# Roots of the table stage on GpSimd, list steps packed closer, and two pieces of layer 2 moved off VectorE

## The chip, the cores and the metric

The kernel runs on one core of one Trainium2 chip. The metric is device time in microseconds; the median of three runs of the kernel before is 4984.45 us (4982.64 to 4987.95).

## What is computed

A graph of 12500 nodes with 256 features and 212500 edges (100000 drawn pairs in both directions and a self loop each, sorted by destination) passes two graph-attention layers and then a feed-forward part with two of eight experts. The reference, cut:

```python
def gat_conv(x, src, dst, W, att_src, att_dst, bias, n_nodes):   # 4 heads of 64
    h = (x @ W).reshape(n_nodes, 4, 64)
    a_src = (h * att_src).sum(-1)
    a_dst = (h * att_dst).sum(-1)
    alpha = leaky_relu(a_src[src] + a_dst[dst])
    m = segment_max(alpha, dst)
    e = exp(alpha - m[dst])
    denom = segment_sum(e, dst)
    w = e / clip(denom, 1e-16)[dst]
    out = segment_sum(w[:, :, None] * h[src], dst)
    return out.reshape(n_nodes, 256) + bias

edges = stack([src, dst]) + self loops
x = x + gat2(relu(gat1(layernorm(x))))     # both with a bias of 256
x = x + ffn(layernorm(x))                  # router, top 2 experts, gelu, layer norm
```

The weights w of a node add up to 1, so a bias added to every h gives the same as a bias added to the sum.

## The kernel before

**Table stage.** The 12500 rows are taken in 20 groups (NT) of five columns of 125 rows. For each group SyncE loads x (four buffers), VectorE takes the statistics of each row (stat, moments), writes minus the mean (centres, which raises x_mean) and works out one over the root of the variance in twelve small steps (root_step, raising x_root). ScalarE centres each column (raising x_norm), TensorE turns it (turn_x) and multiplies it with the extended weights wext[0] of 264 columns (256 features, 4 source and 4 destination logits), and ScalarE scales the product by the root while it copies it to hout (h_copied). SyncE stores the group into the first table. The x tiles, the copies and the edge lists lie over the three G buffers.

Between the groups VectorE works on the edge lists in 30 steps (list_step): it drops a duplicate self edge of each node by packing 1700 words a row, on 125 rows. The number of steps done after group g is 2g+1, the last in group 15. SyncE stores the lists after group LIST_AT = 16 and reads samples of them back (load_starts); VectorE turns the samples into the first nodes of the blocks (list_starts, in its group 18), TensorE spreads them ahead of column 95 (STARTS_AT), and choose picks the path with the blocks. move_rows moves 125 partitions as 112 and 13; the loads and stores of the edge lists are one transfer of 125 each.

**Two layers.** The edges are cut into NC = 108 blocks of up to 1920 edges (15 columns, T, of 128). For each block GpSimd issues 15 indirect gathers of table rows into one of three G buffers (gather); it may start block b when main_done says that TensorE is done with block b-3. VectorE builds one-hot matrices of the destinations for the next block, scans for the segment maximum (TensorE and VectorE carry it over the partitions), forms the logits, and multiplies the rows by their weights (L1523, eight instructions, raising prod_ok). TensorE sums by one-hot products into p_acc. The block before is finished in between: own_step and quotient divide by the denominator and add bias and, in layer 2, the residual (L1379 adds the bias to the residual xres, L1391 scales and adds, four instructions).

In layer 1 ScalarE applies the relu, TensorE turns the result (turn) and multiplies with wext[1] (project), and the rows go to the second table. In layer 2 VectorE also normalises each row of the block before: nine norm steps stand between the products of the block, and norm_apply (L1399, L1400) copies the mask of owned rows and writes xn2 = (x1 - mean) * root. That raises feat_ok; TensorE's turn of the next block waits for it, SyncE stores x1, xn2 and the turned rows. Each engine runs its own program; the order is written out by hand and the loops of the layers are unrolled by six blocks, with three blocks written out ahead and three behind. ScalarE's order in a block is: hT of two blocks back, turned one-hots, own_exp of the block before, exponentials, turned one-hots, the widening copy (L970).

## Time and profile before

| | |
|---|---|
| median of three runs | 4984.45 us |
| profiled execution | 4993.79 us, span 4991.9 us |
| PE busy | 3744.9 us (75%) |
| DVE busy | 3985.4 us (80%) |
| ACT busy | 1614.7 us (32%) |
| POOL busy | 3082.8 us (62%) |
| mean granted TensorE clock | 0.800 |
| DMA | 629.75 MB, 126 GB/s |

PE is TensorE, PEld its weight loads, DVE VectorE, ACT ScalarE, POOL GpSimd, SP SyncE. A share of busy time is an average over stages with different limits, so the stages are looked at apart below. A time counts from the start of the span. In a timeline row the brackets hold the idle time of the engine ahead of the instruction and what ended it; "issue" is time in which the profile shows nothing waited for. Idle time of an engine that is not the bottleneck costs nothing.

### The profile page before, as it was taken

The page shows a single profiled execution, that of the slowest core. Times are in us where ns is not written, and L with a number is a line of the kernel's source. Part 1 is how long each engine was busy: PE and PEld are TensorE (multiplying, and loading weights), DVE is VectorE, ACT ScalarE, POOL GpSimd, SP SyncE. Part 2 cuts the span into 40 slices and gives each one's busy share as a digit, 9 for nine tenths or more (in the row PEclk, how much of TensorE's full clock was granted, in tenths as well). Part 3 has the DMA queues.
Part 4 walks back from the last instruction along what each step waited for, and adds up shares of the span by engine and source line. Part 5 has one row for each costly group of instructions (what it writes and reads, how often), then busy time and mean ns, then how long its engine had stood idle before and what let it go on. Part 6 is the DMA issues. An engine that isn't in the chain of part 4 may idle for free.

```text
span 4991.9 us, 103646 instructions
## 1 busy us (share of the span) xinstructions
PE 3744.9 (75%) x26265; PEld 2950.3 (59%) x26265; DVE 3985.4 (80%) x19447; ACT 1614.7 (32%) x3330; POOL 3082.8 (62%) x3252
## 2 busy tenths in 40 slices
PE   6577777777777777775777777777677777779999
PEld 5455555555555555554555555555555555569998
DVE  7577777777777777776888888888888888967777
ACT  5433333333333333332222222222222222234444
POOL 0377777777777777766777777777777777600000
PEclk9788888888888888886777777777777677789999
DMA  5444444444444444444555555555555555533332
GB/s 172 123 124 124 123 124 122 125 124 122 124 124 122 124 124 123 124 111 112 141 146 138 139 141 139 142 138 142 138 140 140 134 141 139 135 91 85 96 94 75
DMA packets 400115, 629.75 MB, mean 126 GB/s; under 512 B 132895, under 2 KB 290065, under 8 KB 399757
## 3 DMA queue, kind: packets, MB, share of 16 engines
q0 software_dynamic: 155520, 438.15, 33.8%
q1 hardware_dynamic: 244253, 188.51, 13.5%
q14 instruction: 307, 2.51, 0.2%
q8 instruction: 35, 0.57, 0.0%
HBM read 541.28 MB, written 85.22 MB: 126 GB/s over the span
## 4 chain that ended last, share of the span: by engine, by line
DVE 25%; PE 22%; issue 22%; POOL 20%; DMA 7%; ACT 3%; DVEq 1%; SPq 0%; ACTq 0%; POOLq 0%
POOL G L632 20%; PE p_acc L791 7%; DMA G<-table,src_w 6%; PE p_acc L879 3%; PE p_st L875 3%; DVE G L1523 2%; DVE onehot_b L1321 2%; ACT hs L1002 2%; DVE x L1391 2%; DVE rs L1305 2%; PE p_st L718 2%; PE p_rows L758 2%; PE p_xt L879 1%; PE p_h L879 1%; DVE rB L1414 1%
## 5 line engine op out<-in xcount | busy, mean ns | idle before, releaser
L632 POOL DMA_INDIRECT G<-table,src_w x3240 | 3081.2, 951 | 1270.8 <-issue 1115.9
L791 PE MATMUL p_acc<-G,onehot 128*128 128x265 f32 x6480 | 2098.5, 485 | 161.2 <-DVE G L1523 159.1
L791 PEld LDWEIGHTS p_acc<-G,onehot 128*128 128x128 f32 x6480 | 1527.7, 245 | 518.4 <-DVE G L1523 163.5
L1523 DVE TENSOR_TENSOR G<-G,p_h 128x512 f32<-128x512 f32 x1728 | 1049.9, 645 | 16.7 <-DVE x L1391 10.9
L1321 DVE TENSOR_SCALAR onehot_b<-node_iota_b,dloc 128x128 bf16<-128x128 bf16 x3240 | 724.4, 270 | 0.1
L985 ACT COPY hT<-p_xt 128x256 f32<-128x256 f32 x216 | 80.4, 372 | 1870.3 <-PE p_xt L742 1870.3
L718 PE MATMUL p_st<-ident_b,onehot_b 128*128 128x128 bf16 x3240 | 313.2, 251 | 469.7 <-DVE onehot_b L1321 469.6
L718 PEld LDWEIGHTS p_st<-ident_b,onehot_b 128*128 128x128 bf16 x3240 | 224.4, 112 | 582.4 <-issue 319.3
L961 ACT COPY onehotT<-p_st 128x1024 bf16<-128x1024 bf16 (+1 forms) x432 | 412.0, 954 | 376.4 <-PE p_st L718 369.5
L729 PE MATMUL p_expand<-parts_q,onehotT 128*128 128x8 bf16 x9720 | 327.6, 169 | 249.1 <-ACT onehotT L961 248.8
L729 PEld LDWEIGHTS p_expand<-parts_q,onehotT 128*128 128x128 bf16 x9720 | 303.6, 103 | 273.2 <-ACT onehotT L961 268.3
L970 ACT CAST onehot<-onehot_b 128x1920 fp32r<-128x1920 bf16 x216 | 384.7, 1781 | 0.0
L1417 DVE COPY vF<-G 128x60 f32<-128x60 f32 x216 | 46.9, 217 | 422.0 <-DMA G<-table,src_w 371.2
L1002 ACT ACTIVATE hs<-hself,self_s 128x64 f32<-128x64 f32 x864 | 230.0, 336 | 33.4 <-ACT self_s L998 20.0
L994 ACT COPY hout<-p_h 128x264 f32<-128x264 f32 x108 | 40.8, 378 | 611.7 <-PE p_h L751 611.7
L758 PE MATMUL p_rows<-ident,rF 128*4 128x128 f32 x216 | 59.5, 276 | 226.1 <-DVEq L1432 225.5
L758 PEld LDWEIGHTS p_rows<-ident,rF 128*4 128x4 f32 x216 | 17.7, 82 | 305.9 <-DVEq L1432 304.6
L1723 DVE TENSOR_TENSOR hid_lo<-G,hid_hi 128x500 fp32r<-128x500 f32 x200 | 131.2, 677 | 68.7 <-ACT hid_hi L1071 58.2
L1374 DVE SCALAR_TENSOR_TENSOR num<-hs,p_acc 128x256 f32<-128x256 f32 x216 | 91.0, 421 | 104.7 <-ACT hs L1002 104.6
L1085 ACT ACTIVATE G<-p_st,eb 128x500 f32<-128x500 f32 x100 | 67.8, 678 | 279.6 <-PE p_st L875 273.9
L1413 DVE TENSOR_TENSOR_SCAN rF<-penF,vF 128x64 f32<-128x64 f32 x432 | 122.5, 284 | 0.1
L1391 DVE SCALAR_TENSOR_TENSOR x<-num,self_s,xres 128x64 f32<-128x64 f32 x432 | 94.8, 281 | 34.1 <-DVE xres L1379 34.1
(284 smaller groups left out, 6197.8 us busy)
## 6 DMA issues: line engine op xcount, KB each, us to landing
G<-table,src_w POOLq DMA_INDIRECT x3240
hself<-table SPq DMA_DIRECT2D x216, 132.0 KB, 2.2
table<-hout SPq DMA_DIRECT2D x108, 132.0 KB, 1.9
x_d<-x SPq DMA_DIRECT2D x108, 128.0 KB, 2.6
xn_d<-xn SPq DMA_DIRECT2D x108, 128.0 KB, 3.0
xT_d<-hT SPq DMA_DIRECT2D x108, 128.0 KB
xres<-in_x SPq DMA_DIRECT2D x107, 128.0 KB, 2.5
G<-xT_d SPq DMA_DIRECT2D x25, 500.0 KB, 6.6
```

Source lines behind the costliest of these rows:

```text
L632: pool.indirect_dma_start(out=G[r][:, t, 0:HWX], out_offset=None, in_=tables[l], in_offset=bass.IndirectOffsetOnAxis(ap=src_w[q][:, t:t + ...
L718: m = pe.transpose(bankt[:, (t - lo) * P:(t - lo + 1) * P], onehot_b[q][:, t, :], ident_b[:])
L729: m = pe.matmul(p_expand[:, t * 8:t * 8 + 8], onehotT[:, t, :], parts_q[q][:, k, :], start=(k == 0), stop=(k == 2))
L758: m = pe.transpose(p_rows[0:HEADS, i * P:(i + 1) * P], a, ident[:])
L791: m = pe.matmul(p_acc[q][:, 0:GW], onehot[q][:, t, :], G[r][:, t, :], start=(t == 0), stop=(t == T - 1))
L879: return pe.matmul(obank[j][0:NBLK, 0:D], h[:, n, j * NBLK:(j + 1) * NBLK], w[:, n // FT, n % FT, :], start=first, stop=last)
L961: nc.scalar.copy(onehotT[:, lo:hi, :], p_stb[(gi + q * (NGROUPS_ST % 2)) % 2][:, 0:(hi - lo) * P].rearrange("p (t n) -> p t n", n=P)).then ...
L970: nc.scalar.copy(onehot_r[q], onehot_b[q][:]).then_inc(s["wide_ok"], 1)
L1002: m = nc.scalar.activation(hs[:, h * C:(h + 1) * C], hself[r][:, h * C:(h + 1) * C], ACT.Copy, scale=self_s[:, 3, h:h + 1])
L1321: m = vec.tensor_scalar(onehot_b[q][:, t, :], node_iota_b[:, :], dloc[:, t:t + 1], None, ALU.is_equal)
L1391: m = vec.scalar_tensor_tensor(res[:, hc], num[:, hc], self_s[:, 4, h:h + 1], more[:, hc], ALU.mult, ALU.add)
L1523: vec.tensor_tensor(hv, hv, p_weight[:, t0:t1, :].unsqueeze(3).to_broadcast([P, t1 - t0, HEADS, C]), ALU.mult).then_inc(s["prod_ok"], 1)
```

## The change

1. **Roots.** root_step is gone from VectorE. GpSimd takes x_mean, adds epsilon, raises to the power -0.5 (tensor_tensor with a tile neg_half), does one Newton step in four instructions and raises x_root: six dependent instructions on 125x5 a group. VectorE waits for x_root g ahead of the moments of group g+1; the wait for h_copied goes to GpSimd.
2. **Lists.** The number of steps done after group g is 5g//2 + 2, all 30 in group 12. The lists are stored after group 12 (LIST_AT), the samples read after 13, list_starts stands in VectorE's group 16, TensorE spreads ahead of column 90 (STARTS_AT = 18). Loads and stores of the lists go through move_rows.
3. **Bias of layer 2.** project gets a third product, ones (one row) by shift2 (one row of 264: the bias and eight zeros), so the second table holds h plus bias; the addition in quotient goes.
4. **Row scaling of layer 2.** VectorE makes minus the root (the seed MINUS_RSQRT flips the sign), raises norm_ok, and waits for feat_ok of the block before ahead of its next moments. ScalarE (normed, at the end of its block) copies the mask, writes h1 = mean - x1, then xn2 = h1 times minus the root, raising feat_ok.

```diff
@@ SyncE
-                sp.dma_start(dst_i[:, 0:EC], dst.rearrange("(p k) -> p k", p=ER)).then_inc(s_dst, 16)
-                sp.dma_start(src_i, src.rearrange("(p k) -> p k", p=ER)).then_inc(s_dst, 16)
-                sp.wait_ge(s_edge, 1)
+                move_rows(sp, dst_i[:, 0:EC], dst.rearrange("(p k) -> p k", p=ER), s_dst)
+                move_rows(sp, src_i, src.rearrange("(p k) -> p k", p=ER), s_dst)
+                sp.wait_ge(s_edge, 2)
...
+                sp.wait_ge(s_edge, 2)
+                sp.dma_start(shift2[:, 0:D], b2.rearrange("(a n) -> a n", a=1)).then_inc(s_late, 16)
...
-                    sp.dma_start(dpad[bass.ds(OV + 1, M)].rearrange("(p k) -> p k", p=ER), new_dst).then_inc(s_pad, 16)
-                    sp.dma_start(spad[bass.ds(OV, M)].rearrange("(p k) -> p k", p=ER), new_src).then_inc(s_pad, 16)
+                    move_rows(sp, dpad[bass.ds(OV + 1, M)].rearrange("(p k) -> p k", p=ER), new_dst, s_pad)
+                    move_rows(sp, spad[bass.ds(OV, M)].rearrange("(p k) -> p k", p=ER), new_src, s_pad)
@@ GpSimd
+            ch = Chain(pool, pool_s)
+            gp = nc.gpsimd
+            ch.link(gp.memset(neg_half[:], -0.5))
+            for g in range(NT):
+                q = g % 2
+                v, y, t = rs[:, 1, :], rs[:, 3 * q, :], rs[:, 2, :]
+                pool.wait_ge(x_mean, g + 1)
+                if g >= 2:
+                    pool.wait_ge(h_copied, (g - 1) * TB)
+                ch.link(gp.tensor_scalar(v, tab_mv[q][:, :, 1], 1.0, LN_EPS, ALU.mult, ALU.add))
+                ch.link(gp.tensor_tensor(y, v, neg_half[:], ALU.pow))
+                ch.link(gp.tensor_tensor(t, y, y, ALU.mult))
+                ch.link(gp.tensor_tensor(t, t, v, ALU.mult))
+                ch.link(gp.tensor_scalar(t, t, -0.5, 1.5, ALU.mult, ALU.add))
+                gp.tensor_tensor(y, y, t, ALU.mult).then_inc(x_root, 1)
@@ TensorE, project
-                            m = pe.matmul(p_h[:, 0:HWX], hT[q][:, t, :], wext[1][:, t, :], start=(t == 0), stop=(t == KT - 1))
-                        m.then_inc(s["hh_done"], 1)
+                            pe.matmul(p_h[:, 0:HWX], hT[q][:, t, :], wext[1][:, t, :], start=(t == 0), stop=False)
+                        pe.matmul(p_h[:, 0:HWX], ones[:, :], shift2[:, :], start=False, stop=True).then_inc(s["hh_done"], 1)
@@ ScalarE
+                    def normed(b, q, s=s):
+
+                        act.wait_ge(s["norm_ok"], b + 1)
+                        nc.scalar.copy(owned[q][:], chunk_base[:, 1, bass.ds(b, 1)])
+                        ch.link(nc.scalar.activation(h1[:], x1[q][:], ACT.Identity, bias=mv_p[:, 0, 0:1], scale=-1.0))
+                        nc.scalar.activation(xn2[q][:], h1[:], ACT.Copy, scale=rs_p[:, 0, 0:1]).then_inc(s["feat_ok"], 1)
...
-                        if l == 0 and not first:
-                            features(b - 1, *before)
+                        if not first:
+                            if l == 0:
+                                features(b - 1, *before)
+                            else:
+                                normed(b - 1, 1 - q)
@@ VectorE, table stage
             for g in range(NT):
-                q = g % 2
-                if g >= 2:
-                    dve.wait_ge(h_copied, (g - 1) * TB)
-                for i in range(12):
-                    if i % 3 == 0 and g < NT - 1:
-                        m = stat(g + 1, i // 3)
-                    ch.after(c)
-                    c = root_step(i, q)
-                ch.after(c)
-                dve.sem_inc(x_root, 1)
                 if g < NT - 1:
-                    done = ch.do(stat(g + 1, TB - 1))
+                    for j in range(TB):
+                        m = stat(g + 1, j)
+                    done = ch.do(m)
                     if g >= 1:
                         dve.wait_ge(x_norm, g * TB)
+                        dve.wait_ge(x_root, g)
                     c = moments(g + 1, done)
                     centres(g + 1, c)
-                while g >= 1 and listed < min(LIST_STEPS, 2 * g + 1):
+                while g >= 1 and listed < min(LIST_STEPS, (5 * g) // 2 + 2):
@@ VectorE, layer 2
-                            c2 = ch.do(vec.tensor_tensor(xres[q][:], xres[q][:], bias[1][:], ALU.add))
...
-                            ch.after(c2)
...
-                    def norm_apply(b, q, s=s):
-                        vec.tensor_copy(owned[q][:], chunk_base[:, 1, bass.ds(b, 1)])
-                        vec.tensor_scalar(xn2[q][:], x1[q][:], mv_p[:, 0, 0:1], rs_p[:, 0, 0:1], ALU.subtract, ALU.mult).then_inc(s["feat_ok"], 1)
+                    def own_norm(i, b, q, s=s):
+                        if i == 0 and not (isinstance(b, int) and b == 0):
+                            dve.wait_ge(s["feat_ok"], b)
+                        return norm_step(i, x1[q][:], P, MINUS_RSQRT)
...
-                            norm_apply(b - 1, p)
+                            ch.after(own_norm(8, b - 1, p))
+                            dve.sem_inc(s["norm_ok"], 1)
```

Before, VectorE's instructions for one group of the table stage begin like this (BN_STATS are the statistics of the next group, the rs rows the root):

```order
L1221 BN_STATS tab_stats<-G 125x6 [waits x_ok3,h_copied,dve_chain]
L1232 TENSOR_SCALAR rs<-mv 125x5 [waits dve_chain]
L1234 TENSOR_SCALAR rs_i<-rs 125x5 [waits dve_chain]
L1236 TENSOR_SCALAR rs<-rs_i 125x5 [waits dve_chain]
L1221 BN_STATS tab_stats<-G 125x6
L1238 TENSOR_TENSOR rs<-rs 125x5 [waits dve_chain]
L1240 SCALAR_TENSOR_TENSOR rs<-rs 125x5 [waits dve_chain]
L1241 SCALAR_TENSOR_TENSOR rs<-rs 125x5 [waits dve_chain]
L1221 BN_STATS tab_stats<-G 125x6
L1238 TENSOR_TENSOR rs<-rs 125x5 [waits dve_chain]
L1240 SCALAR_TENSOR_TENSOR rs<-rs 125x5 [waits dve_chain]
L1241 SCALAR_TENSOR_TENSOR rs<-rs 125x5 [waits dve_chain]
```

A whole group of the changed kernel, its list steps (L1211, L1213, on xng) among it:

```order
L1255 BN_STATS stats<-G 125x6 [waits x_ok0,dve_chain]
L1255 BN_STATS stats<-G 125x6 x4
L1260 BN_AGGR mv<-stats 125x2 [waits dve_chain,x_root,x_norm]
L1260 BN_AGGR mv<-stats 125x2 x4
L1265 TENSOR_SCALAR tab_centre<-mv 125x5 [waits dve_chain]
L1211 TENSOR_TENSOR xng<-G,sub_base 125x1700
L1213 SCALAR_TENSOR_TENSOR xng<-G,xng 125x1700 [waits dve_chain]
```

The rows of the root are gone, the statistics stand together, and the moments wait for x_root.

Before, ScalarE's row in layer 2 between the exponentials of a block and the first turned one-hots of the next:

```order
L1017 ACTIVATE p_h<-logit 128x60
L957 REGISTER_ALU
L961 COPY onehotT<-p_st 128x896 [waits st_done_l1]
L965 ISA
L970 CAST onehot<-onehot_b 128x1920 [waits main_done_l1,onehot_done_l1]
L982 ISA [waits ft_done_l1]
L985 COPY hT<-p_xt 128x256 [waits stored2_l1_0]
```

The same place in the changed kernel (h is h1, ISA and REGISTER_ALU rows are waits and addresses):

```order
L1047 ACTIVATE p_h<-logit 128x60
L980 REGISTER_ALU
L984 COPY onehotT<-p_st 128x896 [waits st_done_l1]
L988 ISA
L993 CAST onehot<-onehot_b 128x1920 [waits main_done_l1,onehot_done_l1]
L1022 ISA [waits norm_ok_l1]
L1022 COPY owned<-chunk_base 128x1
L1023 ACTIVATE h<-x,mv 128x256
L68 REGISTER_ALU
L1024 ACTIVATE xn<-h,rs 128x256 [waits act_chain]
L1005 ISA [waits ft_done_l1]
L1008 COPY hT<-p_xt 128x256 [waits stored2_l1_0]
```

Behind the widening copy (L970, now L993) stand the copy of the mask, the two passes and, ahead of them, the wait for norm_ok; the wait for ft_done and hT come behind.

Before, the end of VectorE's block in layer 2 (L1523 is the last product, L1305 to L1307 the last Newton step, L1417 the next block's first copy):

```order
L1523 TENSOR_TENSOR G<-G,p_h 128x256
L67 REGISTER_ALU
L1305 TENSOR_SCALAR rs<-rs 128x1 [waits dve_agg_chain]
L67 REGISTER_ALU
L1306 TENSOR_SCALAR rs<-rs 128x1 [waits dve_agg_chain]
L67 REGISTER_ALU
L1307 TENSOR_SCALAR rs<-rs 128x1 [waits dve_agg_chain]
L67 REGISTER_ALU
L1399 ISA [waits dve_agg_chain]
L1399 COPY owned<-chunk_base 128x1
L1400 TENSOR_SCALAR xn<-x,mv,rs 128x256
L1417 COPY vF<-G 128x4x15 [waits gathered_l1_1]
```

And in the changed kernel (L1535 the product, L1318 to L1320 the Newton step, L1429 the copy):

```order
L1535 TENSOR_TENSOR G<-G,p_h 128x256
L68 REGISTER_ALU
L1318 TENSOR_SCALAR rs<-rs 128x1 [waits dve_agg_chain]
L68 REGISTER_ALU
L1319 TENSOR_SCALAR rs<-rs 128x1 [waits dve_agg_chain]
L68 REGISTER_ALU
L1320 TENSOR_SCALAR rs<-rs 128x1 [waits dve_agg_chain]
L68 REGISTER_ALU
L1429 COPY vF<-G 128x4x15 [waits dve_agg_chain,gathered_l1_1]
```

The copy of the mask and the scaling of xn are gone from between the Newton step and the next block.

## Rows read from the trace of the kernel before

**Rows 1.** The windows view, layers 1 and 2: stretch, its length, engines' busy time, clock, DMA.

```profile
200.07:2233.00 2032.93, 1498.63 (x10949) 1135.45 (x10950) 1529.96 (x7932) 655.68 (x1384) 1538.42 (x1620) 0.81 0.47 123
2265.90:4375.00 2109.10, 1516.33 (x10974) 1178.25 (x10974) 1835.20 (x9768) 574.38 (x1181) 1542.80 (x1620) 0.73 0.53 139
```

**Rows 2.** VectorE's timeline, start and length, first and last block of each layer.

```profile
220.56 0.21 DVE L1417 COPY vF<-G 128x60 f32<-128x60 f32 x1 [13.79 <-DMA G<-table,src_w]
...
2233.52 0.21 DVE L1417 COPY vF<-G 128x60 f32<-128x60 f32 x1 [3.35 <-DMA G<-table,src_w]
...
2286.23 0.21 DVE L1417 COPY vF<-G 128x60 f32<-128x60 f32 x1 [13.36 <-DMA G<-table,src_w]
...
4367.77 0.21 DVE L1417 COPY vF<-G 128x60 f32<-128x60 f32 x1
```

**Rows 3.** VectorE's timeline, layer 2, two rounds of the loop of six blocks.

```profile
3048.83 0.21 DVE L1417 COPY vF<-G 128x60 f32<-128x60 f32 x1 [2.78 <-issue]
...
3165.05 0.27 DVE L1417 COPY vF<-G 128x60 f32<-128x60 f32 x1 [2.99 <-issue]
```

**Rows 4.** VectorE's timeline, table stage: statistics of groups, and the last list step.

```profile
12.36 1.73 DVE L1221 BATCH_NORM_STATS2 stats<-G 125x6 f32<-125x256 f32 x5
...
14.68 0.42 DVE L1221 BATCH_NORM_STATS2 tab_stats<-G 125x6 f32<-125x256 f32 x1
...
30.18 0.43 DVE L1221 BATCH_NORM_STATS2 stats<-G 125x6 f32<-125x256 f32 x1 [10.96 <-DMA G<-in_x]
...
148.51 3.52 DVE L1207 TENSOR_TENSOR_SCAN xng<-G 125x1616 f32<-125x1616 f32 x1
...
156.44 0.43 DVE L1221 BATCH_NORM_STATS2 stats<-G 125x6 f32<-125x256 f32 x1
...
160.97 0.43 DVE L1221 BATCH_NORM_STATS2 tab_stats<-G 125x6 f32<-125x256 f32 x1
```

**Rows 5.** VectorE's timeline, table stage, the start of list_starts.

```profile
181.23 0.06 DVE L1127 MEMSET firsts<- 1x1 f32 x1 [15.64 <-DMA firsts<-dpad]
```

**Rows 6.** ScalarE's timeline, table stage: scaled columns, nine apart, and the last.

```profile
161.22 0.48 ACT L946 ACTIVATE hout<-p_expand,rs 125x264 f32<-125x264 f32 x1
...
172.01 0.48 ACT L946 ACTIVATE hout<-p_h,rs 125x264 f32<-125x264 f32 x1
...
193.94 0.48 ACT L946 ACTIVATE hout<-p_expand,rs 125x264 f32<-125x264 f32 x1 [0.41 <-PE p_expand L694]
```

**Rows 7.** GpSimd's timeline: a small instruction, and the first gather.

```profile
1.62 0.13 POOL L606 IOTA row_iota<- 128x1 f32 x1
...
200.07 1.10 POOL L632 DMA_INDIRECT G<-table,src_w  x1 [197.76 <-issue]
```

**Rows 8.** VectorE's timeline, one block of layer 2.

```profile
3017.86 0.17 DVE L1376 RECIPROCAL self_s<-self_s 128x4 f32<-128x4 f32 x1
...
3018.66 0.87 DVE L1391 SCALAR_TENSOR_TENSOR x<-num,self_s,xres 128x64 f32<-128x64 f32 x4 [0.32 <-DVE xres L1379]
...
3026.64 0.21 DVE L1307 TENSOR_SCALAR rs<-rs 128x1 f32<-128x1 f32 x1
...
3027.38 0.21 DVE L1417 COPY vF<-G 128x60 f32<-128x60 f32 x1
```

**Rows 9.** VectorE's timeline, the same division in a block of layer 1.

```profile
1039.47 0.17 DVE L1376 RECIPROCAL self_s<-self_s 128x4 f32<-128x4 f32 x1
1039.79 0.87 DVE L1391 SCALAR_TENSOR_TENSOR num<-num,self_s,bias 128x64 f32<-128x64 f32 x4
```

**Rows 10.** ScalarE's timeline, layer 2, its first instruction of a block.

```profile
3012.89 0.37 ACT L985 COPY hT<-p_xt 128x256 f32<-128x256 f32 x1 [11.80 <-PE p_xt L742]
```

**Rows 11.** Groups of instructions, TensorE: busy time, mean ns, idle before.

```profile
L751 PE MATMUL p_h<-wext,hT 128*128 128x264 f32 x432 | 115.8, 391 | 0.5 <-ACT hT L985 0.5
```

**Rows 12.** The windows view, table stage: two stretches while the lists are stored.

```profile
168.00:170.00 2.00, 2.00 (x12) 1.54 (x11) 0.00 (x0) 1.86 (x6) 0.00 (x0) 1.00 0.84 264
...
174.00:176.00 2.00, 0.00 (x0) 0.00 (x0) 0.00 (x0) 0.00 (x0) 0.00 (x0) 0.50 0.32 133
```

More of the change, by code:

```diff
@@ L47 @@
 RSQRT_MAGIC = float(0x5F3759DF)
+MINUS_RSQRT = RSQRT_MAGIC - float(1 << 31)
 TOP_K = 2
-STARTS_AT = 19
-LIST_AT = 16
+STARTS_AT = 18
+LIST_AT = 12
 class Chain:
```

41 lines of the change are left out of this document (16 added, 25 removed).

## The prediction

> **What bounds the kernel now.** I read the time by stage first [rows 1, 2], then the path of one block, then the table stage. The profiled execution took 4993.79 us (span 4991.9), 9.3 us above the median of 4984.45 us; the terms are taken from it, and their sum is taken off the median.
>
> Four stages follow each other: the table stage (0 to about 200 us), layer 1 (to 2233), layer 2 (2266 to 4385) and the feed-forward part. In layer 1 GpSimd issues one gather after another: 1620 in 2033 us, 1.254 us each, 18.81 us for the 15 of a block. VectorE is busy only 1530 us of it and waits 3.35 us for the gathered rows at a block's start [rows 1, 2]. So layer 1 runs at GpSimd's rate. Layer 2 has the same 1620 gathers, but from the first block's start on VectorE to the last's it takes 2081.5 us against 2013.0 us [rows 2], and VectorE is busy 1835 us. Six blocks of its loop take 116.22 us, 3.0 us of that an issue gap at the jump back [rows 3]; 90 gathers at 1.254 us would take 112.9. So VectorE sets layer 2's time, by 3.3 us in six blocks.
>
> In the table stage VectorE works without a gap until the lists are done at 152.03 us; a group costs 4.53 us without list work [rows 4]. Then everything stands for 15.64 us until the stored lists come back [rows 5], and the last column is scaled at 194.4 us, 5.7 us ahead of the first gather [rows 6, 7].
>
> **Layer 2.** Three things leave VectorE in each block. (a) The bias addition: in layer 2 the reciprocal starts at 3017.86 and the scaling at 3018.66, 0.80 us; in layer 1, which has no such addition, 0.32 us [rows 8, 9]. Gain 0.48 us. (b) The copy of owned and the row scaling: last Newton step at 3026.64, next block at 3027.38, 0.74 us [rows 8]; with only the 0.21 us step, its chain wait and two increments left I put 0.32. Gain 0.42 us. Together 0.90 us a block, 5.4 us in six: VectorE alone would need 110.8 us, below the gathers' 112.9 with 2.1 us to spare. Thus layer 2 becomes like layer 1, and the gain ends at GpSimd: 2081.5 - 2013.0 = 68.5 us at most. Its gathers are a little longer in layer 2 (1542.8 against 1538.4 us, more DMA traffic beside them) [rows 1], which takes 4.4 us: **64 us**. The 3.0 us issue gap stays, but three G buffers carry it, as in layer 1. What is late next is GpSimd.
>
> What is added there: ScalarE gets a small copy and two passes over 128x256. A copy of that size takes 0.37 us and a pass with a bias may take 0.5, so about 1.1 us. They stand behind the widening copy, where ScalarE is idle 11.8 us in each block [rows 10]. ScalarE now waits there for norm_ok, given at the end of VectorE's block. Behind it stand the copy of hT and the first turned one-hots, which wait for TensorE, which itself is held until VectorE's carries, about 3 us into the next block. So 1.1 us is covered by 3 us; SyncE's stores of x1 and xn, behind feat_ok, come 1 us later and have a whole block. VectorE's added wait for feat_ok ahead of the next moments asks for a pass that ended a dozen us before. If the cover failed fully, 1.1 us a block would come back; 0.35 us of it is spare, and 0.75 x 108 = 81 us would be more than the 64.
>
> **Layer 1.** TensorE gets one product of 264 columns with one row of weights a block; the neighbour of that width takes 0.391 us [rows 11]. It stands ahead of the next one-hots, on an engine that is ahead of the gathers by VectorE's 3.35 us wait [rows 2]. Cost nothing in the steady blocks; at the layer's end two of them are on the path: 0.8 us.
>
> **Table stage.** VectorE loses the twelve root steps. Statistics, moments and centres alone take 2.3 us a group, from 12.36 to 14.68 [rows 4]; I take 2.4. The list work is the same: from 30.18 to 152.03 are 121.85 us for 15 groups at 4.53, which leaves 53.9 us for the 30 steps. They now end in group 12 instead of 15.
> Start: group 1 waited until 30.18 for x [rows 4], since the edge lists go as 125 rows. Such a transfer has a DMA share of 0.32 and 133 GB/s, transfers in 112 and 13 have up to 0.84 and 264 GB/s [rows 12]. Up to the third part of x some 4.1 MB are wanted; at 200 GB/s that is 21 us, I take 22. Bounds: 30.2 (no gain) and 17 (264 GB/s).
> List phase: 12 x 2.4 + 53.9 = 82.7 us, plus 3 us (0.25 a group, an estimate for roots and lists in each other's way): 22 + 86 = 108 us. ScalarE's group 12 is done at about that time.
> Rest: ScalarE alone takes 10.8 us for nine columns, 1.20 each [rows 6]; seven groups are 35 columns, 42 us: 150 us. The lists, stored in group 12 and spread over the engines, have three groups (18 us) before list_starts asks for them; the stop of 15.64 us was that wait. SyncE's load_starts now waits for them with the last two loads of x and a table store queued behind it, which are wanted about two groups later. I add 4 us for what of this shows. VectorE's added wait for x_root ahead of the moments asks for the root of two groups back, GpSimd's for h_copied for a group two back: both long there. Table end 154.4 instead of 194.4: **40 us**. Bounds: 100 columns at 1.20 behind 22 us, 142 (gain 52); and a gain of 20 if the roots are slow.
>
> The roots are now six dependent GpSimd instructions on 125x5. The trace has none like it: the nearest row is a small iota of 0.13 us, the longest the first gather at 1.10 us [rows 7]; with a hop between two of at most the 0.30 us that separate gathers (1.254 less 0.950 busy [rows 1]), and at least 0.07, a group's root costs between 6 x 0.2 = 1.2 and 6 x 1.4 = 8.4 us; I take 3 us, nearer the small ones, as the tiles are small. A value under 6.0 us a group is hidden, since the centres are given a group ahead; at 8.4 GpSimd bounds the stage: 20 x 8.4 + 20 = 188 us, gain 6. The pow inside may be longer than its neighbours; that is within these bounds.
> In the list phase both engines read SBUF. The Trainium skill, "SBUF — State Buffer", section "SBUF: two separate sides", says a VectorE instruction with two SBUF inputs and a GpSimd one that reads SBUF exclude each other for a whole instruction. By it a root step could stand behind a list step for its whole length; no row of this kernel shows it, as GpSimd reads nothing in this stage.
>
> Sum: 64 + 40 - 1 = 103 us; 4984.45 - 103 = **4881 us**.
>
> **Rivals.**
> B, layer 2 keeps a bound on VectorE: the freed time is smaller (0.4 us a block, if (b) frees only sequencer time) or waits for ScalarE's hs grow. Then six blocks take 113.8 us and the gain is 18 x 2.4 = 43; with the table's 40: 4902. For it: the spare of 2.1 us in six blocks is thin. Against: both pieces stand bare in VectorE's timeline.
> C, the roots bound the table stage: root steps alternate with list steps (each waits for one of 53.9/30 = 1.8 us, then goes), so that with the last three in a row it is ready 6 to 7 us after the centres and holds up ScalarE, and outside the lists the six steps alone take near 7. A group takes 7.5 us throughout: end at 22 + 20 x 7.5 = 172, gain 22, total 4899.
> The skill's rule on the port is one way to C.
> D, slower: the GpSimd chain takes over 12.1 us a group (six at 2.0), above the 8.4 bound from the rows. The stage then ends after 22 + 20 x 12.1 = 264, 69 us late, and eats layer 2's 64. At 13 us a group: 4984 + 88 - 63 = 5009. Against: nothing in the trace on GpSimd lasts 2 us.
> E, ScalarE's added passes come on the path fully (1.1 us a block): layer 2 loses 81 - 64 = 17, the table gives 40: 4984 - 22 = 4962.
> F, better: table at its 142 bound and no late transfer, gain 52 + 64 - 1: 4869.
>
> **How the numbers follow.** Chances: forecast 0.56, B 0.13, C 0.15, F 0.09, D 0.03, E 0.03, no change 0.01. The forecast's own spread is 4870 to 4893; with F below and B and C above I give 4860 to 4920. Faster by over 0.2% (10 us, about what a measurement here tells from none) 0.95, within 0.02, slower 0.03.
>
> **What would show it.** In the changed profile: VectorE's first copy of a block in layer 2 waits for the gather by 0.2 to 1 us in most blocks, and from first to last block are about 2017 us; GpSimd's wait for p_acc in layer 2 is gone but for the 0.30 gaps; layer 1 unchanged at 18.81 us a block; first gather near 160 us; ScalarE's wait for the root under 1 us in late groups; no 15 us wait for firsts. Wrong would be: GpSimd steps over 1 us each, VectorE's list steps stretched beyond 1.8 us on average, layer 2 at 19 us a block, or the third part of x landing at 30 us again.

## The result

The changed kernel takes **4894.51 us** (median of four, 4891.44 to 4898.31) against 4983.55 us (4982.51 to 4987.95): a ratio of 0.982, 95% interval 0.9803 to 0.9837. That is 89 us faster; forecast were 103 us, and 4881 us. The profiled executions are 4898.31 us (span 4896.5) after and 4993.79 us before, 95.5 us apart. First the stages, by the same marks as in [rows 1, 2]. The windows view of the changed kernel, columns as in [rows 1]; the stretches are the table stage up to the first gather, the first block's gathers, layer 1, layer 2 and the rest:

```profile
0.00:157.47 157.47, 131.72 (x627) 97.42 (x627) 106.40 (x314) 115.81 (x307) 79.06 (x135) 0.98 0.68 197
157.47:178.10 20.63, 3.46 (x60) 2.79 (x60) 4.50 (x29) 3.61 (x3) 15.76 (x17) 0.50 0.42 113
178.10:2189.00 2010.90, 1555.25 (x11104) 1159.71 (x11104) 1517.67 (x7905) 652.74 (x1382) 1520.71 (x1604) 0.82 0.46 124
2242.33:4290.00 2047.67, 1508.31 (x10950) 1170.95 (x10950) 1771.59 (x9454) 689.81 (x1501) 1526.24 (x1604) 0.74 0.53 142
4290.00:4896.50 606.50, 566.19 (x3612) 516.17 (x3612) 455.98 (x1096) 265.34 (x440) 0.00 (x0) 0.96 0.37 90
```

VectorE's timeline of the changed kernel, the first copy of a block: the first block of each layer, the last of layer 2 (number 107), and three around a jump back of its loop:

```profile
178.10 0.21 DVE L1429 COPY vF<-G 128x60 f32<-128x60 f32 x1 [13.81 <-DMA G<-table,src_w]
...
2242.33 0.21 DVE L1429 COPY vF<-G 128x60 f32<-128x60 f32 x1 [13.37 <-DMA G<-table,src_w]
...
2642.20 0.21 DVE L1429 COPY vF<-G 128x60 f32<-128x60 f32 x1 [3.46 <-issue]
2661.82 0.21 DVE L1429 COPY vF<-G 128x60 f32<-128x60 f32 x1 [0.24 <-DVE rs L1320]
...
2755.71 0.21 DVE L1429 COPY vF<-G 128x60 f32<-128x60 f32 x1 [3.67 <-issue]
...
4270.20 0.21 DVE L1429 COPY vF<-G 128x60 f32<-128x60 f32 x1 [0.24 <-DVE rs L1320]
```

| stretch | before | after | gain | forecast |
|---|---|---|---|---|
| start to vF(0) of layer 1 | 220.56 | 178.10 | 42.5 | 40 |
| layer 1, first to last vF | 2013.0 | 2010.9 | 2.1 | 0 |
| to vF(0) of layer 2 | 52.7 | 53.3 | -0.6 | -1 |
| layer 2, vF(0) to vF(107) | 2081.5 | 2027.9 | 53.6 | 64 |
| rest, to the span's end | 624.1 | 626.3 | -2.2 | 0 |

Six blocks of layer 2 now take 113.51 us (2642.20 to 2755.71), where [rows 3] had 116.22 and 90 gathers alone need 112.9. VectorE's waits in layer 2 of the changed kernel (line waited for: total us, times, longest):

```profile
DVE num L1387 <- ACT hs L1032: 61.0, 104, 0.9
DVE vF L1429 <- issue: 60.4, 16, 4.3
DVE vF L1429 <- DVE rs L1320: 20.2, 79, 0.4
...
DVE vF L1429 <- DMA G<-table,src_w: 9.9, 10, 2.2
DVE pen L1348 <- issue: 7.2, 17, 0.4
```

The rows are those from 2290 us on, 105 blocks. The first copy waits for the gather in 10 of them only. In 79 it waits about 0.24 us for VectorE's own last Newton step, behind which norm_ok is given, and at the 16 jumps it waits 3.8 us on average for nothing that the profile shows. A line outside this cut, dloc L1330 <- issue, adds 4.8 us in 17 times.

In the table stage the third part of x lands at 22.48 instead of 30.18 [rows 4], the last list step starts at 102.89 instead of 148.51, list_starts at 124.72 no longer waits for firsts [rows 5], and the first gather stands at 157.47 instead of 200.07 [rows 7]. VectorE's timeline of the changed kernel, and behind it GpSimd's first gather:

```profile
22.48 1.74 DVE L1255 BATCH_NORM_STATS2 stats<-G 125x6 f32<-125x256 f32 x5 [5.17 <-DMA G<-in_x]
...
102.89 3.52 DVE L1241 TENSOR_TENSOR_SCAN xng<-G 125x1616 f32<-125x1616 f32 x1
...
120.62 1.73 DVE L1255 BATCH_NORM_STATS2 tab_stats<-G 125x6 f32<-125x256 f32 x5 [3.12 <-DMA G<-in_x]
124.72 0.06 DVE L1161 MEMSET firsts<- 1x1 f32 x1
...
157.47 1.22 POOL L654 DMA_INDIRECT G<-table,src_w  x1 [15.37 <-issue]
```

### The profile page after: what moved, and what is told of

It reads as the page before. It is cut to its first block, busy times and chain, and to the rows that moved or that the text cites. A ratio compares the mean times of both kernels' runs of the same rounds, so it can differ in the third digit from the quotient of the medians.

```text
span 4896.5 us, 104082 instructions
## 1 busy us (share of the span) xinstructions
PE 3787.3 (77%) x26481; PEld 2962.9 (61%) x26481; DVE 3874.4 (79%) x18883; ACT 1736.2 (35%) x3654; POOL 3157.2 (64%) x3374
## 4 chain that ended last, share of the span: by engine, by line
PE 24%; POOL 24%; issue 22%; DVE 20%; DMA 7%; ACT 3%; DVEq 1%; SPq 0%; ACTq 0%; POOLq 0%
POOL G L654 24%; PE p_acc L814 8%; DMA G<-table,src_w 6%; PE p_acc L902 3%; PE p_st L898 3%; DVE G L1535 2%; ACT hs L1032 2%; DVE onehot_b L1334 2%; DVE x L1402 2%; PE p_rows L781 2%; PE p_h L902 1%; PE p_xt L902 1%; PE p_st L741 1%; DVE rs L1318 1%; PE p_rows L898 1%
## 5 line engine op out<-in xcount | busy, mean ns | idle before, releaser
L1535 DVE TENSOR_TENSOR G<-G,p_h 128x512 f32<-128x512 f32 x1728 | 1049.9, 646 | 16.8 <-DVE x L1402 13.6
L1429 DVE COPY vF<-G 128x60 f32<-128x60 f32 x216 | 49.1, 227 | 450.4 <-DMA G<-table,src_w 369.9
L993 ACT CAST onehot<-onehot_b 128x1920 fp32r<-128x1920 bf16 x216 | 384.7, 1781 | 0.0
L1022 ACT COPY owned<-chunk_base 128x1 f32 (+1 forms) x108 | 20.7, 191 | 679.4 <-DVEq L1543 674.3
```

What stands on the lines that cost most here:

```text
L993: nc.scalar.copy(onehot_r[q], onehot_b[q][:]).then_inc(s["wide_ok"], 1)
L1535: vec.tensor_tensor(hv, hv, p_weight[:, t0:t1, :].unsqueeze(3).to_broadcast([P, t1 - t0, HEADS, C]), ALU.mult).then_inc(s["prod_ok"], 1)
```

## The experiments

Each run was timed in rounds against the kernel before. The table gives the median, the ratio to before with its interval, and from the trace the first gather and layer 2 from vF(0) to vF(107), all us.

| run | median | ratio (95%) | first gather | layer 2 |
|---|---|---|---|---|
| after | 4894.5 | 0.982 (0.9803 to 0.9837) | 157.5 | 2027.9 |
| table_only | 4949.5 | 0.993 (0.9915 to 0.9945) | 157.3 | 2078.3 |
| bias_on_vector | 4935.2 | 0.9897 (0.9881 to 0.9912) | | 2066.3 |
| scaling_on_vector | 4906.0 | 0.9841 (0.9826 to 0.9856) | | 2037.6 |
| late_signal | 4884.5 | 0.9799 (0.9786 to 0.9813) | 156.2 | 2015.3 |
| moved_by_8 | 4890.3 | 0.9812 (0.9797 to 0.9827) | 156.8 | 2023.7 |
| moved_by_24 | 4884.4 | 0.9804 (0.9789 to 0.9819) | 157.5 | 2015.5 |
| lists_112_alone | 4970.3 | 0.997 (0.996 to 0.9981) | 186.6 | 2072.3 |
| roots_on_vector | 4912.8 | 0.9856 (0.9839 to 0.9872) | 181.2 | 2018.3 |
| lists_125 | 4911.6 | 0.9852 (0.9836 to 0.9869) | 171.4 | 2030.2 |
| two_more_newton | 4914.2 | 0.9859 (0.9843 to 0.9876) | 175.9 | 2025.9 |
| late_lists | 4880.1 | 0.9797 (0.9783 to 0.981) | 150.1 | 2016.2 |
| late_lists_12 | 4881.1 | 0.9795 (0.9781 to 0.9808) | 152.7 | 2016.5 |

**table_only.** Layer 2 as it was; the table stage as changed.

```diff
-                        pe.matmul(p_h[:, 0:HWX], ones[:, :], shift2[:, :], start=False, stop=True).then_inc(s["hh_done"], 1)
+                        m.then_inc(s["hh_done"], 1)
...
+                            c2 = ch.do(vec.tensor_tensor(xres[q][:], xres[q][:], bias[1][:], ALU.add))
...
-                                normed(b - 1, 1 - q)
...
-                            dve.sem_inc(s["norm_ok"], 1)
+                            norm_apply(b - 1, p)
```

> The changed kernel with layer 2 as it was (bias addition, copy of owned and row scaling on VectorE again, no bias product). Theory 1 (the two gains are independent, each in its own stage): the table stage ends near 157 us as in the changed kernel (a gain of 42.6), layer 2 takes the 2081.5 us of before, and the total is 4983.6 - 43 + 1 = 4941 us (ratio 0.9915). Rival (a part of layer 2's 53.6 us came with the earlier table or another state of the DMA queues): the total lies below 4930 and vF(0) to vF(107) of layer 2 is under 2070 us.

The first gather is at 157.33 and layer 2 takes 2078.3 us: the two gains stand apart, as theory 1 has it. The total is 8.5 us above its 4941. By medians the table stage seems worth 36 us (4985.6 to 4949.5), while the first gather comes 42.7 us earlier. Before's layer 2 in its profiled execution was 2081.5 us; lists_112_alone, with the same layer 2 code at the same place in VectorE's program, shows 2072.3. Its median of 4970.3 plus the 13.5 us by which its first gather is earlier gives 4983.8, the median of before. So the execution from which the forecast took its terms, 10.2 us above its median, was probably a long one in layer 2, by some 9 us. The 6 us that table_only lacks then lie in its layer 2, 6.0 us longer than in lists_112_alone; why it is longer was not tried.

**bias_on_vector and scaling_on_vector.** Each gives one half of the layer 2 work back to VectorE. The first makes the first two of the edits just shown, the bias:

```diff
-                        pe.matmul(p_h[:, 0:HWX], ones[:, :], shift2[:, :], start=False, stop=True).then_inc(s["hh_done"], 1)
...
+                            c2 = ch.do(vec.tensor_tensor(xres[q][:], xres[q][:], bias[1][:], ALU.add))
```

The second makes the others, the copy of owned and the row scaling:

```diff
-                                normed(b - 1, 1 - q)
...
+                            norm_apply(b - 1, p)
```

> The changed kernel with layer 2's bias added by VectorE again (0.48 us a block), row scaling still on ScalarE. Theory 1 (VectorE and GpSimd are about equal in the changed kernel, gathers 112.9 us in six blocks, VectorE then 116.2 - 6 x 0.29 = 114.5): layer 2 is bound by VectorE at 114.4 us in six blocks, near 2050 us from first to last block, total 4894.5 + 22 to 26 = 4917 to 4921. Rival 2 (VectorE still sets all of layer 2, no floor by the gathers): the whole 0.48 x 107 = 51 us come back, total 4946. Rival 3 (the gain came from the row scaling alone, with the bias addition hidden by the wait for ScalarE's hs ahead of it): no loss, 4895.

> The changed kernel with the copy of owned and the row scaling on VectorE again, bias by TensorE. Measured in the changed kernel, these two cost VectorE 0.29 us a block more than their replacement. Theory 1 (VectorE 116.2 - 6 x 0.48 = 113.3 us in six blocks against 112.9 of the gathers): layer 2 near 2035 us, total 4894.5 + 5 to 12 = 4900 to 4906. Rival 2 (VectorE still sets all of it): 0.29 x 107 = 31 us, total 4926. Rival 3 (ScalarE's added passes cost as much as they free): 4895 or below, and VectorE's wait for hs is shorter than the 61.7 us of the changed kernel.

The bias addition back costs 38.4 us of layer 2 (2027.9 to 2066.3) and 41 us of the total, between theory 1's 24 and rival 2's 51. The scaling back costs 9.7 us and 11.5, inside theory 1's 5 to 12. Seen from table_only the scaling alone brings 12.0 us (2078.3 to 2066.3), the bias alone 40.7 (2078.3 to 2037.6), both 50.4: nearly a sum. One difference between these runs is in no edit: the changed kernel's issue gaps on pen and dloc, 12.0 us, are in none of the other three. So each price holds an unknown part from the place of the loop, which a later pair of runs puts at up to 12 us; against moved_by_24, which has none of these gaps either, the bias costs 50.8 us, rival 2's 51, and the scaling 22.1. In each comparison the bias is the larger part. VectorE was therefore still the bound through most of the gain, and the floor of the gathers took little. GpSimd's waits in layer 2 (2290 to 4250 us) agree; first of table_only, then of bias_on_vector, then of the changed kernel:

```profile
POOL G L654 <- PE p_acc L814: 56.4, 27, 4.7
```
```profile
POOL G L654 <- PE p_acc L814: 52.7, 42, 4.5
```
```profile
POOL G L654 <- PE p_acc L814: 14.8, 37, 1.9
```

A gather's usual gap is 0.3 us, so 37 waits of that are 11 of the 14.8 us. Where the scaling's worth went is in VectorE's rows. The 0.29 us a block that its timeline gives back (0.74 before, 3003.87 to 3004.32 = 0.45 after) is 31 us in 107 blocks. But at the jumps nothing is gained: their issue gaps grow from 46.4 us in table_only (16 times, longest 3.3) to 61.0 us in bias_on_vector (17 times, 4.3), and from the last Newton step to the next first copy a jump takes 3.78 us on average in the one and 3.80 in the other. That leaves 26 us in the other 90 blocks, and 12 were measured: the waits for hs, p_acc, the gather and p_rows and those between VectorE's own steps grow by 1 to 3 us each, some 13 us together.

**late_signal.** norm_ok for a block is given behind the first two copies of the next one.

```diff
                         ch.after(c)
+                        if l == 1 and later and not (isinstance(b, int) and b == 1):
+                            dve.sem_inc(s["norm_ok"], 1)
                         c = scans()
...
-                            ch.after(own_norm(8, b - 1, p))
-                            dve.sem_inc(s["norm_ok"], 1)
+                            c = own_norm(8, b - 1, p)
+                            if not more:
+                                ch.after(c)
+                                dve.sem_inc(s["norm_ok"], 1)
```

> The changed kernel, but VectorE gives norm_ok for a block only behind the first two copies of the next block, so that it no longer waits 0.24 us for its last Newton step ahead of them. Theory 1 (VectorE is still a bound of layer 2 beside the gathers, which then wait for p_acc): the 0.24 us wait that 79 blocks show goes, GpSimd's 15.5 us of waiting for p_acc shrink, layer 2 falls from 2027.9 to about 2017 us, total 4894.5 - 7 to 12 = 4883 to 4888. Rival 2 (the gathers alone hold layer 2, 4 to 15 us above layer 1 because each is longer beside the added traffic): no change, 4894, and the first copy's wait for the gather grows by what is saved. Rival 3 (ScalarE's two passes, now 0.5 us later, push its copies of the turned one-hots onto the path): 5 to 20 us slower.

10 us less, 4884.5, and layer 2 at 2015.3 us: what theory 1 says. The wait for rs is gone and the first copy waits for the gather in 39 blocks. But the gaps on pen and dloc are gone too, and the next two runs show that the lower time alone doesn't prove theory 1.

**moved_by_8 and moved_by_24.** The table runs below were made first. Among them roots_on_vector has layer 2's code unchanged, with all its 0.24 us waits, and still took 2018.3 us. So a fourth theory came up: the place of VectorE's loop in the program. The second run has 24 in the place of 8.

```diff
             link(vec.memset(carF[:, 0:1], -BIG))
+            for _ in range(8):
+                link(vec.memset(carF[:, 0:1], -BIG))
```

> The changed kernel with 8 more tiny memsets on VectorE ahead of layer 1 (about 0.1 us each with the chain wait), which move everything behind them by 8 instructions and change nothing else. In the run with the roots on VectorE, layer 2's code is the same and yet took 2018.3 us instead of 2027.9, with issue gaps of 59.5 us instead of 72.4 (the gaps on pen and dloc, 12 us, missing). Theory 4 (where VectorE's loop lies in the program sets the issue gaps behind its jump): layer 2 moves by several us with no change to its work, its gaps on pen and dloc (17 times each in the changed kernel) go or others come, and layer 2 comes out near 2018 or near 2028 according to them. Rival (the 9.6 us came from something that the roots on VectorE change, as GpSimd's program or the stages' timing): layer 2 stays at 2026 to 2030 and the gaps as they were; total 4895 plus 1.

> The same with 24 memsets: a second place for the loop. Theory 4: the issue gaps of VectorE in layer 2 differ from those of the changed kernel (72.4 us) or of the move by 8, and layer 2's time follows them, between 2015 and 2032 us. Rival: 2026 to 2030 us again with the same gaps; total 4895 plus 2 to 3.

Moved by 24 instructions, and with no other difference, layer 2 takes 2015.5 us instead of 2027.9 and the kernel 4884.4 us; moved by 8 it is 2023.7 and 4890.3. How much of that is more than scatter the table runs show: lists_125 and two_more_newton leave VectorE's loop where the changed kernel has it, show the same gaps on pen and dloc and take 2030.2 and 2025.9 us. So 12.4 us is well outside the scatter of one place and 4.2 us hardly is; in device time the slowest run of moved_by_24 (4889.33) is below the fastest of the changed kernel (4891.44), though the intervals of their ratios overlap, and the runs of moved_by_8 are not separated. The issue gaps moved in both, as theory 4 has it, but moved_by_8 came near neither 2018 nor 2028. VectorE's waits in layer 2 of moved_by_24:

```profile
DVE vF L1431 <- issue: 58.1, 16, 4.1
DVE vF L1431 <- DVE rs L1322: 19.9, 78, 0.3
DVE vF L1431 <- DMA G<-table,src_w: 8.7, 11, 2.7
DVE G L1537 <- issue: 3.8, 19, 0.2
DVE alpha L1473 <- issue: 3.8, 14, 0.3
```

The gaps on pen and dloc (12.0 us) are gone (in moved_by_8 as well), others of 7.6 us have come, and those at the jump are 2.3 us less; the 0.24 us waits are all there. GpSimd then never waits longer than its own gap for p_acc:

```profile
POOL G L654 <- issue: 459.6, 1509, 0.3
POOL G L654 <- PE p_acc L814: 8.5, 28, 0.3
```

Where the 12.4 us lie: the gathers themselves, from layer 2's first to its last, take 2037.97 us in the changed kernel (2221.99 to 4259.96) and 2033.05 in moved_by_24 (2221.08 to 4254.13), 4.9 us; the other 7.5 us are VectorE's lag, since vF(107) starts 10.24 us after the last gather in the one and 2.75 in the other. The sum of the gaps does not order all the runs (65.0 us with 2023.7, 66.8 with 2015.5), so how much a gap costs depends on where it falls, and that stays open. As late_signal also moves the code, its 10 us may be its wait, its place, or both: moved_by_24 reaches the same with the wait kept.

**lists_112_alone, roots_on_vector and lists_125.** The three parts of the table stage: the transfers, the schedule of the lists, the roots.

lists_112_alone is the kernel before with this edit, for dst_i and src_i and for the two stores, and lists_125 is the changed kernel with the same undone:

```diff
-                sp.dma_start(dst_i[:, 0:EC], dst.rearrange("(p k) -> p k", p=ER)).then_inc(s_dst, 16)
+                move_rows(sp, dst_i[:, 0:EC], dst.rearrange("(p k) -> p k", p=ER), s_dst)
...
-                    sp.dma_start(spad[bass.ds(OV, M)].rearrange("(p k) -> p k", p=ER), new_src).then_inc(s_pad, 16)
+                    move_rows(sp, spad[bass.ds(OV, M)].rearrange("(p k) -> p k", p=ER), new_src, s_pad)
```

roots_on_vector is the changed kernel with GpSimd's chain out and before's twelve root steps in:

```diff
-                ch.link(gp.tensor_scalar(v, tab_mv[q][:, :, 1], 1.0, LN_EPS, ALU.mult, ALU.add))
-                ch.link(gp.tensor_tensor(y, v, neg_half[:], ALU.pow))
...
+                for i in range(12):
+                    if i % 3 == 0 and g < NT - 1:
+                        m = stat(g + 1, i // 3)
+                    ch.after(c)
+                    c = root_step(i, q)
```

> The kernel before with the list transfers alone as 112 and 13 rows. Theory 1: the third part of x lands near 22.5 instead of 30.2 us, VectorE's unbroken work ends 7.7 us earlier, the wait for firsts stays near 13 to 16 us since everything moves together, total 4985 - 8 to 10 = 4975 to 4977. Rival (the 15.64 us wait is the time that the 125-row stores take, so it shrinks too): total 4968 or below. Rival 3: no change, 4983 to 4986.

> The changed kernel with the roots computed by VectorE again, but the list steps two to three a group, the lists stored after group 12 and moved as 112 and 13. Theory 1 (the roots' twelve steps cost 4.53 - 2.4 = 2.1 us of VectorE in a group while the lists are on, and nothing behind them, where ScalarE's 6.0 us a group covers 4.53): lists end at 22.5 + 12 x 4.53 + 53.9 = 131 us instead of 106, the stage ends 20 to 25 us later, total 4894.5 + 20 to 25 = 4915 to 4919. Rival (the earlier list schedule and the faster transfers brought all of it, the roots were hidden): 4895 to 4900. Rival 3 (the roots are the whole gain of the table stage): 4930 or above.

> The changed kernel with the edge lists loaded and the finished lists stored as one transfer of 125 rows each again. Theory 1 (VectorE's start is set by the third part of x behind those transfers): that part lands near 30 us instead of 22.5, every group is 7 to 8 us later, and the total is 4894.5 + 8 = 4902 to 4904. Rival (the table stage has slack there, since ScalarE's 1.20 us a column catches up): 4895 to 4898. Rival 3 (the store in 125 rows is the larger part, since it was behind the 15.64 us wait for firsts): a wait for firsts of over 3 us appears and the total is over 4908.

Set in a row, each step moves the first gather: 200.07 before, 186.60 with the transfers (13.5), 181.18 with the earlier lists as well (5.4), 157.47 with the roots on GpSimd (23.7). The transfers act twice: the third part of x lands at 22.60, and the wait for firsts shrinks from 15.64 to 9.27 us, so both theory 1 and the rival hold in part and 4970.3 lies between them. Taken out of the changed kernel they cost 13.9 us of the first gather, about half at the start and half at a later load of x, and 17.1 us of the total (4911.6), where theory 1 put 8 to 10. VectorE's timeline of lists_125:

```profile
28.55 1.73 DVE L1255 BATCH_NORM_STATS2 stats<-G 125x6 f32<-125x256 f32 x5 [11.72 <-DMA G<-in_x]
...
132.60 1.73 DVE L1255 BATCH_NORM_STATS2 tab_stats<-G 125x6 f32<-125x256 f32 x5 [9.87 <-DMA G<-in_x]
```

In the changed kernel these read 22.48 and 5.17, and 120.62 and 3.12. Rival 3's total of over 4908 came, but not its wait for firsts: the load of x behind the lists in SyncE's queue came late instead. In roots_on_vector the last list step ends at 130.8 us (131 expected) and the first gather 23.7 us later than in the changed kernel (20 to 25 expected). Its total is 4912.8, 18 us more and below the 4915 to 4919 expected, as its layer 2 is the shorter one.

**two_more_newton.** Eight more small steps in each root on GpSimd.

```diff
+                for _ in range(2):
+                    ch.link(gp.tensor_tensor(y, y, t, ALU.mult))
+                    ch.link(gp.tensor_tensor(t, y, y, ALU.mult))
+                    ch.link(gp.tensor_tensor(t, t, v, ALU.mult))
+                    ch.link(gp.tensor_scalar(t, t, -0.5, 1.5, ALU.mult, ALU.add))
                 gp.tensor_tensor(y, y, t, ALU.mult).then_inc(x_root, 1)
```

> The changed kernel with two more refinement steps of each root on GpSimd: 14 dependent instructions a group instead of 6. Alone a small one takes 0.19 to 0.20 us and 0.08 of gap, so a group's root takes 2.55 + 8 x 0.27 = 4.7 us where VectorE has no list steps. Theory 1 (a GpSimd instruction stands behind VectorE's list step, so that the chain is stretched in the list phase, but VectorE then waits for the root and leaves GpSimd alone): the chain bounds the stage in the list phase, 10 to 20 us are lost, total 4905 to 4915, and VectorE shows waits ahead of its moments. Rival 2 (the lengthening is the same for each step and nothing limits it: 14 x 1.0 = 14 us a group against 7.0, over 12 groups): 70 us or more, 4965. Rival 3 (the root chain has room; its stretched rows only look long): 4.7 is under 6.0, no change, 4893 to 4896.

19.7 us more, 4914.2; the first gather is 18.4 us later. ScalarE's waits for the root grow from 6.8 to 23.4 us, those of VectorE ahead of its moments from 10.9 to 30.0 us. Its rows in the table stage name ScalarE's centring (L958), which is late as ScalarE is:

```profile
DVE tab_mv L1265 <- ACT G L958: 17.6, 7, 3.8
...
DVE mv L1265 <- ACT G L958: 12.4, 8, 3.6
```

All of it is lost in the list phase: ScalarE ends its group 12 at 126.19 instead of 107.92 us. That is theory 1: had the list steps no hold on the chain, 4.7 us of root would lie under 6.0 at no cost (rival 3), and had the stretch no limit, 70 us would be lost (rival 2). So with six steps the chain has little room in the list phase: ScalarE waits only 6.8 us in all for roots.

**late_lists and late_lists_12.** A version to beat both. late_lists is late_signal with the first three edits, late_lists_12 has the last one too (and the loop's helper then counts three buffers in a round of twelve as well).

```diff
-STARTS_AT = 18
-LIST_AT = 12
+STARTS_AT = 19
+LIST_AT = 14
-                while g >= 1 and listed < min(LIST_STEPS, (5 * g) // 2 + 2):
+                while g >= 1 and listed < min(LIST_STEPS, 2 * g + 2):
...
-                    ch.steps(NC, 3, 3, agg_block, unroll=6)
+                    ch.steps(NC, 9, 3, agg_block, unroll=12)
```

> The changed kernel with norm_ok given behind the next block's first copies (alone 4884.5) and, in the table stage, two list steps a group instead of two to three, the lists stored after group 14 and their starts asked for a group later. In the changed kernel a group takes 7.0 us of VectorE in the list phase and ScalarE needs 6.0. Theory 1 (ScalarE's 1.20 us a column is then the bound throughout): the stage ends 4 to 8 us earlier, first gather near 151 instead of 157.5, total 4877 to 4881. Rival (the stored lists come back too late for list_starts, or the loads of x queue behind them, since only two groups lie between): a wait for firsts or x of 5 us or more, total 4885 or above.

> The same with VectorE's loop over twelve blocks instead of six, so that its jump back and the 3.4 us issue gap there come half as often, in both layers. Theory 1 (with the late signal layer 2 runs at the rate of the gathers, GpSimd waits for p_acc no longer than its own 0.30 us gap): no change against the run with the loop of six, within 3 us, while VectorE's issue gaps fall by about 25 us and its waits for the gather grow by as much. Rival (VectorE's jump still costs, as a stall that the three buffers don't carry): 5 to 12 us faster. Rival 3 (the longer program brings issue gaps inside the loop): slower by 5 us or more.

The first gather comes at 150.12, 6.1 us before late_signal's (156.20); a wait of 5.5 us for firsts shows that the lists now come just too late. The median is 4.4 us lower, which the intervals don't separate. At 4880.1 us, inside theory 1's 4877 to 4881, it is the lowest median; late_lists_12, late_signal and moved_by_24 are not told apart from it by their intervals. The loop of twelve brings nothing, as theory 1 says: the issue gaps at the jump fall from 56.2 us (16 times) to 23.4 (7 times), the waits for the gather grow from 34.3 to 80.2 us, and layer 2 stays at 2016.5. There GpSimd's rate is the floor, and it is the 2017 us of the forecast.

## Why the prediction was right and where it was wrong

The total is 13 us above the forecast. The profiled executions differ by 95.5 us where the sum said 103, which is 7.5. The other 6 come from the step "the terms are taken from it, and their sum is taken off the median": before's profiled execution lies 10.2 us above the median of 4983.55, after's 3.8 above its own, and by lists_112_alone's 2072.3 us most of that excess probably sat in the very stage that was priced.

**Layer 2, 64 us: the direction right, the size 10.4 us too large (53.6).** The failed step is "VectorE alone would need 110.8 us, below the gathers' 112.9 with 2.1 us to spare". (a), 0.48 us for the bias addition, was shown in rows: reciprocal to scaling is 0.32 us now (3013.95 to 3014.27), and it is the greater part of the gain in the runs (38 to 41 us, 51 against moved_by_24). (b), "I put 0.32" for what is left behind the last Newton step, is 0.45 in the trace, as the increment of norm_ok needs the step's end and the next block's copy stands behind it: 0.29 us a block instead of 0.42. VectorE's timeline of the changed kernel, at a jump, behind a last Newton step and at the reciprocal:

```profile
2638.52 0.21 DVE L1320 TENSOR_SCALAR rs<-rs 128x1 f32<-128x1 f32 x1
2642.20 0.21 DVE L1429 COPY vF<-G 128x60 f32<-128x60 f32 x1 [3.46 <-issue]
...
3003.87 0.21 DVE L1320 TENSOR_SCALAR rs<-rs 128x1 f32<-128x1 f32 x1
3004.32 0.22 DVE L1429 COPY vF<-G 128x60 f32<-128x60 f32 x1 [0.24 <-DVE rs L1320]
...
3013.95 0.17 DVE L1389 RECIPROCAL self_s<-self_s 128x4 f32<-128x4 f32 x1
3014.27 0.87 DVE L1402 SCALAR_TENSOR_TENSOR x<-num,self_s,xres 128x64 f32<-128x64 f32 x4
```

At the jumps (b) gives back nothing. From the last Newton step to the next first copy this one takes 3.68 us; the jump before 3048.83 [rows 3] took 3.61 (its step, L1307, starts at 3045.22), and the 16 of layer 2 take 4.02 us on average before and 3.99 after. The pieces that were taken away had run inside that time, so the gap grew by them: "The 3.0 us issue gap stays" was wrong, it is 3.8 on average (60.4 us in 16, where before has 50.8 in 16). In six blocks (b) is thus worth 5 x 0.29 in place of 6 x 0.42, 1.1 us less, and two kinds of 17 issue gaps (12.0 us) that no row of before showed at these lines take 0.7 more. That is 1.8 of the spare 2.1 us and leaves VectorE at 112.6, level with the gathers; six blocks took 113.51, and how the last 0.9 us come about was not tried. moved_by_24 shows the forecast state: 2015.5 us, and 4884.4 in total.

**"Waits for the gather in most blocks" was wrong**: 10 of 105. In late_lists_12 it is 77.

**The cover on ScalarE: right.** Its timeline in a block of layer 2 of the changed kernel:

```profile
3004.26 0.19 ACT L1022 COPY owned<-chunk_base 128x1 f32 x1 [6.30 <-DVEq L1543]
3004.36 0.50 ACT L1023 ACTIVATE h<-x,mv 128x256 f32<-128x256 f32 x1
3004.90 0.51 ACT L1024 ACTIVATE xn<-h,rs 128x256 f32<-128x256 f32 x1
3009.18 0.37 ACT L1008 COPY hT<-p_xt 128x256 f32<-128x256 f32 x1 [3.78 <-PE p_xt L765]
```

The three end 1.15 us after norm_ok, and 3.78 us of waiting still follow; "1.1 us is covered by 3 us" is what stands here. Rival E fell. **Layer 1: right**, 2010.9 against 2013.0, and 0.6 us at its end where 0.8 were put.

**Table stage, 40 us: 42.5 by the trace.** The 36 by medians probably hold the longer layer 2 of table_only. The start at 22 (22.48), lists done at 108 (106.4) and the first gather "near 160" (157.47) came one by one. The 4 us put for late transfers are 3.1 us at 120.62. The schedule's own share, 5.4 us, was not separated in the forecast.

**The roots, 3 us a group: 2.55 alone, 4.2 to 6.1 in the list phase.** The sum didn't turn on it, but the bounds nearly did. Both engines of the changed kernel in the list phase:

```profile
43.81 1.92 DVE L1211 TENSOR_TENSOR xng<-G,sub_base 125x1700 int32<-125x1700 int32 x1
43.99 1.80 POOL L627 TENSOR_SCALAR rs<-mv 125x5 f32<-125x5 f32 x1 [3.73 <-DVE tab_centre L1265]
45.76 1.93 DVE L1213 SCALAR_TENSOR_TENSOR xng<-G,xng 125x1700 int32<-125x1700 int32 x1
45.87 2.85 POOL L628 TENSOR_TENSOR rs<-rs,neg_half 125x5 f32<-125x5 f32 x1
47.73 1.73 DVE L1255 BATCH_NORM_STATS2 tab_stats<-G 125x6 f32<-125x256 f32 x5
48.80 0.19 POOL L629 TENSOR_TENSOR rs<-rs 125x5 f32<-125x5 f32 x1
...
52.21 1.19 POOL L628 TENSOR_TENSOR rs<-rs,neg_half 125x5 f32<-125x5 f32 x1
52.31 1.05 DVE L1221 TENSOR_SCALAR G<-xng 125x1700 int32<-125x1700 int32 x1
...
77.64 1.04 DVE L1221 TENSOR_SCALAR G<-xg 125x1700 int32<-125x1700 int32 x1
77.82 0.91 POOL L627 TENSOR_SCALAR rs<-tab_mv 125x5 f32<-125x5 f32 x1 [0.55 <-DVE tab_centre L1265]
```

L627 takes 0.20 us alone and 1.80 here, and ends within 0.1 us of VectorE's instruction on two tensors; the pow takes 1.17 alone and 2.85 behind the second such instruction. A step that begins inside L1221, a shift with one tensor, is held as well: L627 takes 0.91 us at 77.82 and ends with it. Beside the statistics (L1255) a step takes its usual 0.19 us, and the pow at 52.21, which began 0.10 us ahead of the shift, its usual 1.19. VectorE is not held: that shift takes its usual 1.05 us although the pow lasts to 53.40, and the long instructions of the list steps add up to 51.04 us, where before has 50.99.

The Trainium skill ("SBUF — State Buffer", section "SBUF: two separate sides") names two kinds of VectorE instruction that exclude a GpSimd one, for the whole instruction and whichever starts first: one with two SBUF inputs, if the GpSimd one reads SBUF, and one in a 2-port perf mode. The prediction had only the first. The trace agrees for GpSimd's steps beside an instruction on two tensors (1.80 and 2.85 us above); whether L1221 runs in such a mode no row shows. It differs where GpSimd starts first, as VectorE's 1.05 us at 52.31 shows, and there the measurement decides. The hold did not lead to rival C, because only some of the six steps meet such an instruction: ScalarE waits 6.8 us in all for roots.

The rivals: B (VectorE keeps a bound, 43 us from layer 2) has the right mechanism: the freed time was smaller, though the waits for hs did not grow (65.2 us in layer 2 before, 61 after). By the profiled executions the gain of 53.6 us lies between B and the forecast; against the 2072.3 us of lists_112_alone it is 44.4, which is B's. C, D, E and F did not come.

## What to carry to other kernels

When work is taken off an engine until it nearly meets the next bound, count the gap at its jump back anew: instructions at a loop's end that wait for nothing can run inside the jump's time, and taking them away then gains nothing there. A signal that waits for the last result can be given behind the first instructions of the next block; here that took 10 us off, of which the place of the code may be a part. And before a difference of a few tenths of a per cent is put down to an edit, run the same code moved by a few instructions.

## What the runs showed of the hardware

- The same loop on VectorE, moved by 8 and 24 instructions, changed layer 2 by 4.2 and 12.4 us, where three executions with the loop at one place lie between 2025.9 and 2030.2; issue gaps of 0.2 to 0.4 us appeared at other lines, once or about once a round. Why they fall where they fall was not tried.
- A pow of 125x5 on GpSimd took 1.17 us, the small operations beside it 0.19 to 0.20, with 0.08 us between dependent ones.
- In the list phase only GpSimd was held: a step that began inside a VectorE instruction on two tensors or inside the one-tensor shift L1221 lasted at least to about that instruction's end, up to 3.33 us instead of 0.20 (L627 at 103.07, inside the 3.52 us of L1241). VectorE's instructions kept their length.
- A jump back of VectorE's loop took 4.0 us from the last Newton step to the next block's first copy, with 0.6 us of work inside it (before) and without (after).
